# The second FFN's projection matmuls issued two by two between the dispatch matmuls, seven blocks ahead

## What was changed

A projection loops over its chunks c outside and the two halves dh inside, and can be issued one chunk (two matmuls) at a time. Three projections, not two, are issued ahead of the loop; steps 0 to 3 issue the projection of block n+3 after the transposes; from step 4 on the projection of block n+3 is issued within the dispatch of block n-4, two matmuls ahead of each of the 8 dispatch matmuls.

```diff
-            def project(n):
-                if n > 0:
+            def project(n, cs=range(8)):
+
+                if n > 0 and cs[0] == 0:
                     e.wait_ge(v_pa, n)
-                for dh in range(2):
-                    for c in range(8):
+                for c in cs:
+                    for dh in range(2):
                         i = e.matmul(bank(dh), sa[:, 1024 * n + 128 * c: 1024 * n + 128 * (c + 1)],
                                      wp_sb[:, 1024 * c + 512 * dh: 1024 * c + 512 * (dh + 1)],
                                      start=(c == 0), stop=(c == 7))
-                i.then_inc(p_pj, 1)
+                if cs[-1] == 7:
+                    i.then_inc(p_pj, 1)
...
                 for c in range(8):
                     r = 8 * n + c
+                    if f == 1 and n + 7 < 16:
+                        project(n + 7, [c])
                     if r >= len(banks):
                         e.wait_ge(*di_evacuated(f, r - len(banks)))
...
             if f == 1:
                 project(0)
                 project(1)
+                project(2)
             for n in range(20):
                 if n < 16:
                     tokens(n)
-                if f == 1 and n + 2 < 16:
-                    project(n + 2)
+                if f == 1 and n < 4:
+                    project(n + 3)
```

## The program it belongs to

```python
def ffn(x, controller, f1, bias, f2):        # x is a layer norm of the input
    grouped = x.reshape(B, L // 32, 32, d)
    logits = einsum('bgtd,des->bgtes', grouped, controller) + tie
    perm = (logits == max(logits, axis=tokens of the group))
    dispatched = einsum('bgtd,bgtes->bgesd', grouped, perm)
    inner = relu(einsum('bgesd,desf->bgesf', dispatched, f1) + bias)
    return einsum('bgesd,bgtes->bgtd', einsum('bgesf,esfd->bgesd', inner, f2), perm)

x = x + 0.5 * ffn(layernorm(x))
x = x + (attention(layernorm(x)).reshape(B, L, d) @ Wp + bp)   # the projection
x = x + 0.5 * ffn(layernorm(x))
```

## Baseline

| what | value |
|---|---|
| time, median of 3 | 3440.03 us (3435.8 to 3440.33) |
| the profiled execution: its time, its span | 3444.94 us, 3443.2 us |
| spans of the 8 cores | 3423.7 to 3443.2 us |
| busy share of the span: PE, DVE, ACT, POOL | 86%, 47%, 29%, 9% |
| projection matmuls L563 (256) | first starts at 2990.8, last at 3216.4 us |
| granted clock of TensorE from 3100 to 3240, slices of 20 us | 0.77 0.84 0.67 0.78 0.83 0.74 0.68 |
| busy PE in the same slices, us of 20 | 10.10 15.58 12.54 14.62 15.12 10.12 13.88 |

### Its profile

How to read it: one execution, slowest core, us unless ns; L and a number is a source line. 1 busy time by engine, 2 the same in 40 slices (tenths; PEclk the granted TensorE clock), 3 DMA queues, 4 the chain that set the end, 5 groups by cost and what they waited for, 6 DMA issues and landing times.

```text
span 3443.2 us, 52658 instructions; the slowest of 8 cores (3423.7 to 3443.2 us)
## 1 busy us (share of the span) xinstructions
PE 2978.3 (86%) x18256; PEld 1481.5 (43%) x18256; DVE 1616.7 (47%) x3891; ACT 991.5 (29%) x1905; POOL 322.3 (9%) x463
## 2 busy tenths in 40 slices
PE   4777229999999999999999999999999999556776
PEld 2343015444544544454445445444544544322243
DVE  4656344535454453545445354545445251334455
ACT  3443102232323223232322223232222223112342
POOL 1112321010010101010010101001010000000111
PEclk9678559999999999999999999999999999777798
DMA  3285877283656637373754637375655420511197
GB/s 96 43 130 130 187 133 118 52 135 63 118 71 113 114 58 122 63 119 63 124 90 90 105 68 123 54 128 84 99 81 96 69 52 16 122 68 74 31 148 220
DMA packets 445807, 333.16 MB, mean 97 GB/s; under 512 B 337136, under 2 KB 356208, under 8 KB 445552
## 3 DMA queue, kind: packets, MB, share of 16 engines
q0 software_dynamic: 109968, 205.55, 35.7%
q1 hardware_dynamic: 335584, 124.27, 17.0%
HBM read 396.85 MB, written 25.17 MB: 123 GB/s over the span
## 4 chain that ended last, share of the span: by engine, by line
PE 75%; DMA 9%; DVE 8%; issue 4%; ACT 3%; POOL 1%; DVEq 0%; SPq 0%; ACTq 0%; POOLq 0%
PE psF L768 26%; PE psF L795 20%; PE psF L751 13%; PE psF L673 3%; PE psF L612 2%; DMA xa<-x 2%; DMA PT_sb<-P_sb 2%; ACT P_sb L1181 2%; PE psO L590 2%; PE psF L563 2%; PE psF L779 2%; DVE mxv L1052 2%; PE psO L731 1%; PE psF L642 1%; DMA nat<-wkqv 1%
## 5 line engine op out<-in xcount | busy, mean ns | idle before, releaser
L795 PE MATMUL psF<-ln_fm,Q_sb 128*128 128x512 bf16 (+3 forms) x5120 | 976.6, 348 | 42.7 <-ACT P_sb L1181 42.7
L768 PE MATMUL psF<-ln_fm,M_sb 128*128 128x512 bf16 x4096 | 886.7, 379 | 0.0
L795 PEld LDWEIGHTS psF<-ln_fm,Q_sb 128*128 128x128 bf16 x5120 | 467.3, 98 | 501.1 <-issue 64.4
L1165 ACT ACTIVATE Q_sb<-psF,u_sb 128x512 bf16<-128x512 f32 x512 | 351.7, 687 | 1012.6 <-PE psF L768 1012.6
L768 PEld LDWEIGHTS psF<-ln_fm,M_sb 128*128 128x128 bf16 x4096 | 400.6, 98 | 483.4
L1181 ACT ACTIVATE P_sb<-psF,nmx 128x1024 bf16<-128x1024 f32 (+7 forms) x416 | 336.7, 815 | 811.5 <-DVE nmx L1067 810.9
L751 PE MATMUL psF<-wk_sb,wq_sb 128*128 128x512 bf16 x2048 | 456.1, 382 | 43.1 <-DVE M_sb L1019 42.6
L1052 DVE TENSOR_REDUCE mxv<-psF 128x1 f32<-128x512 f32 (+2 forms) x224 | 236.6, 1068 | 299.4 <-PE psF L795 299.1
L751 PEld LDWEIGHTS psF<-wk_sb,wq_sb 128*128 128x128 bf16 x2048 | 196.9, 98 | 273.8 <-issue 48.9
L509 POOL DMA_DIRECT2D nat<-wkqv x256 | 136.1, 542 | 1847.4 <-DVE nat L979 1845.8
L1019 DVE CAST M_sb<-psF 128x512 bf16<-128x512 f32 x256 | 176.4, 691 | 211.5 <-PE psF L751 211.4
(11 more groups left out here) (81 smaller groups left out, 1805.5 us busy)
## 6 DMA issues: line engine op xcount, KB each, us to landing
nat<-wkqv POOLq DMA_DIRECT2D x256, 256.0 KB, 7.7
wq_sb<-wqT POOLq DMA_DIRECT2D x16, 2048.0 KB, 19.5
wk_sb<-wkT POOLq DMA_DIRECT2D x16, 2048.0 KB, 29.0
f2s<-f POOLq DMA_DIRECT2D x16, 1024.0 KB, 10.4
xs<-xa SPq DMA_DIRECT2D x32, 512.0 KB, 2.9
xa<-x SPq DMA_DIRECT2D x16, 512.0 KB, 3.7
f1s<-f POOLq DMA_DIRECT2D x16, 512.0 KB, 12.9
xlb<-f POOLq DMA_DIRECT2D x16, 512.0 KB, 11.6
```

Of the source, the lines that this page charges most:

```text
L768: i = e.matmul(bank(b), M_sb[:, 1024 * c + 128 * jb: 1024 * c + 128 * (jb + 1)], ln2_fm[:, 2048 * c + 512 * ts: 2048 * c + 512 * (ts + 1)] ...
L795: i = e.matmul(bank(b, kw), Q_sb[:, 2048 * c + 128 * qb: 2048 * c + 128 * (qb + 1)], ln2_fm[:, 2048 * c + 512 * i2: 2048 * c + 512 * i2 + kw],
L1165: e.activation(Q_sb[:, 2048 * jb + 512 * ts: 2048 * jb + 512 * (ts + 1)], bank((RQ[h] + n) % 6), AF.Identity, bias=u_sb[:, 8 * (h % 2) + j ...
```

## On the chip

New time over old: 0.9866, so faster.

The changed kernel takes 3400.68 us (median of 3, 3397.32 to 3864.54) against 3440.03 us. The execution of 3864.54 us had one die at a lower clock throughout, and such executions are left out of every ratio here. The ratio is 0.9866, 95% interval 0.9835 to 0.9897: the kernel is faster, by 35 to 57 us. The forecast was 3396 us.

A forecast was written before the change was run, and what follows sets the result against it. The prediction took the stage to be bound by TensorE and VectorE waiting for each other in turn; its terms, 19 + 6 + 23 + 4 - 7 + 4 = 49 us, were shaded to 44, giving 3396 us, range 3376 to 3420.

The forecast's parts named there:

- a ring and not a full engine: Second-FFN block pipeline: in each step TensorE idles 4.95 us for VectorE, then VectorE idles 4.03 us for the next projection.
- Early steps: Steps before the first dispatch: additions 12.68 us apart would come to 6.5 us a step, winning 19 us over three.
- 6 us from the third projection: Start of the pipeline: the third projection fills the idle time before the first transposes, winning 6 us.
- 7.7 us at each of three logits: Logits steps: transposes, projection, additions and moments run under the logits, winning 7.7 us three times, 23 us.
- Plain steps win 0.6 us: Most steady steps: 4.03 us of VectorE's wait goes, dispatch grows 3.4 us net, so each wins 0.6 us.
- the 4 us forecast for these steps: Steady steps: the wins of 0.6 us each were to make 4 us in all.
- 7.7 less 3.4 each: Logits: 7.7 us won at each; the two steps just before logits pay 3.4 us of longer dispatch, 7 us.
- 15.4 - 7 + 4: Logits and steady steps: 7.7 us won per logits, 7 us lost in two steps just before logits, 4 us won in steady steps.
- The last steps win about 4: End of the pipeline: the last steps win about 4 us.
- The strongest way to the other side: Interleaved dispatches stay at the lower clock, 6.9 us against 4.03 saved; early steps bound by ScalarE and stores; about 3455 us; slower 0.05.
- the 44: Whole stage: the summed win of 49 us, shaded to 44 as residual stores and loads get half the time per early step.

## Looking back

### Why the prediction was right, and where its terms were off

The main cause of the gain is the lead of one more block: each projection is issued a block further ahead than before. The block pipeline, from the first projection matmul to the last dispatch matmul of the second FFN, went from 279.7 to 226.4 us (median of the 8 cores). The lead pays in two places. In the early steps, ahead of the first dispatch, the additions of a block's projection follow the ones before them at 5.15 us, where it was 11.7 to 13.2; with the lead raised there alone the pipeline was 29.2 us shorter. At the logits the transposes, projection and additions no longer stand between the last logits matmul and VectorE's reading of the logits. The interleaving, which the change is named for, has no part in the gain: with the same projections issued whole behind the dispatch the pipeline took 226.7 us, with them interleaved 226.4.

Step by step (all on core 0; a plain step is one without logits):

- That the stage is a ring and not a full engine, TensorE waiting 4.95 us for VectorE and VectorE then 4.03 us for TensorE: right. The change took away the second wait and left the first at 4.67 us.
- Early steps, forecast 6.5 us each in place of 12.68, 19 us over three: right in kind, too small. They take 5.15, and 22.1 us was won. The win has two parts, of which the forecast named only the first: in one such step TensorE's wait fell from 5.75 to 0.60 us, and the transposes and projection behind it from 6.93 to 4.55, as the granted clock over them rose from 0.65 to 1.00. ScalarE's chain of normalization, for which the estimate had left room, just fits beside the projection and the additions.
- 6 us from the third projection in the idle time before the first transposes: 6.6.
- 7.7 us at each of three logits, which come every fourth step: at the first it was 10.4 us (23.5 us from the additions of block 5 to the reading before, 13.1 after). The logits' own matmuls went from 9.92 to 7.12 us, as TensorE came to them at the upper clock. The sum had no term for that.
- Plain steps win 0.6 us, as 3.4 us of longer dispatch stands against 4.03 of wait: the mechanism was right, the size a little off. In a first one the dispatch grew by 3.8 us. The four plain steps that both kernels have went from 13.63, 13.63, 13.86 and 13.93 us to 13.39, 13.52, 13.22 and 13.61, which is 1.3 us in all; the step behind each reading of logits won 2.7 more over the two, so that the 4 us forecast for these steps came out, though mostly not in the plain ones. At the second and the third logits the forecast was 7.7 less 3.4 each; 4.0 and 4.1 us were won. From the first reading of logits to the third the terms make 15.4 - 7 + 4 = 12.4 us; measured were 12.2.
- "The last steps win about 4": they won 2.0, 43.2 us between the last two readings of logits becoming 41.3. Step 12 still carries a projection in its dispatch, and only step 13 is rid of it.
- The strongest way to the other side, a lower clock through the dispatch and early steps bound by ScalarE and the stores: the second part didn't happen; of the first, the clock stayed low for most of each dispatch and rose within it (granted clock 0.67 over one). With TensorE's wait filled by 14 more matmuls in six steps a step fell from 13.4 to 10.89 us and the pipeline from 226.4 to 209.7: in each of these steps 2.5 us is what the lower clock costs the interleaved dispatch.

The terms of the pipeline thus make 22.1 + 6.6 + 10.4 + 12.2 + 2.0 = 53.3 us, against 49 forecast and 44 after shading. That the measured time came within 5 us of the forecast is in part luck, since the pipeline won 9 us more than the 44 and the time did not show it. The medians differ by 39, and the ratio of 0.9866 stands for 46. In the two profiled executions the slowest core's span fell by 48.2: 53.2 in the pipeline and 1.8 behind it, less 6.8 by which that core came later to it. The stages ahead, which the change does not touch, spread the cores' arrival by more than that, 2974.7 to 2997.6 us in the changed kernel (the last two times of a row are the first and last start of the projection's matmuls; before, core 0, then after, cores 0 and 7):

```profile
L563 PE MATMUL psF<-wp_sb,sa x256: 376/380/635, 2990.8 to 3216.6; 128*128 128x512 bf16 x128
```

```profile
L564 PE MATMUL psF<-wp_sb,sa x256: 376/379/634, 2997.6 to 3169.6; 128*128 128x512 bf16 x128
...
L564 PE MATMUL psF<-wp_sb,sa x256: 376/379/634, 2974.7 to 3144.1; 128*128 128x512 bf16 x128
```

Most of the rest of the distance, from 48 to 39, is that the profiled executions don't stand at their medians: 3444.94 against 3440.03 us, and 3397.32 against 3400.68. The interval of the ratio, 35 to 57 us, holds all of these. What spreads the cores' arrival was not tried.

Neither the change nor the prediction had seen the better place. TensorE's wait for the dispatch matrix is 4.67 us long in every plain step, and a projection takes 3.6 us. With each projection issued whole behind the transposes, one block further ahead than before and never within a dispatch, a plain step took 8.75 us, the pipeline 189.8 us and the kernel 3357.9 us, a ratio of 0.974 (0.9696 to 0.9785). Against the changed kernel's step of 13.39 us that is 4.6 us: 2.5 for the clock, which stays at its upper level once the wait is filled, and 2.1 for what the 16 matmuls add to a dispatch at that level.

Behind a wait of 4.67 us the changed kernel's 512-column matmuls start 0.43 us apart from 3059.24 to 3064.31 us, and then 0.22 apart, which are the two levels of 1.2 and 2.4 GHz. "TensorE: Matmul & The Clock Gate" of the Trainium skill, section "Wait — 56ns, not 53.3ns?", gives 426.7 and 215.7 ns for such matmuls back to back at the two levels; this trace agrees. The same page's section "HAM oscillation — how this bites in real kernels" tells of a kernel whose bursts of matmuls each start at the lower clock since a DMA wait lies between them; here the wait is on VectorE, with the same effect, and filling it with 14 more matmuls took the effect away: their distance behind it was 0.22 us from the first on.

### What to carry to other kernels

When two engines wait for each other in turn, work that is made early belongs in the producer's own wait, not in the part of the ring that both wait for: in a plain step of this kernel, moved into the dispatch a projection cost 3.8 us where it saved 4.03, and moved into the wait it cost nothing. Read off the trace which of the two waits a change removes and which stays, and look at the clock behind the one that stays. A lead of one more block can be worth most where the pipeline fills and where a long block of other work comes in between, not in its plain steps.

### What the runs showed of the hardware

Useless work paid: 84 matmuls that compute nothing of the result, placed in TensorE's waits, shortened the pipeline by 16.7 us, since the granted clock no longer fell. With waits of up to 1.5 us between bursts of matmuls the granted clock stood at 1.00 from 3010 to 3130 us (core 5, with each projection issued whole behind the transposes and a block further ahead than before); with waits of 4.67 us in the changed kernel it was 0.67 in the dispatch behind one.

The cores of one execution came to the second FFN up to 44 us apart, with the same program and inputs of the same size (2975.9 to 3020.4 us with the projections whole behind the dispatch; 2977.5 to 2990.8 before the change). What spreads them stays open: in that first execution the two cores that came last had the lowest mean granted clock, 0.932 and 0.934 against 0.942 for the first, but in the changed kernel's the first and the last core both had 0.946. A difference in a stage of some 10 us can't be read from the time of the slowest core in a few executions, but the stage's own length, taken on each core, repeats within 4 us in each kernel.
